# Vector steps of the first own sequence interleaved with the second sequence's first Newton iteration, its feed-forward one iteration later

## Chip, cores and metric

One Trainium2 chip, all 8 of its cores, one launch. Each core runs the same program on its own data. The metric is the device time in microseconds of the slowest core.

## What is computed

16 token sequences of 128 tokens go through one layer. The part around the change is, per sequence, 16 heads `h` with a 128x128 softmax matrix `K` each, whose inverse is approximated by six Newton steps, and a feed-forward block behind it:

```python
K = kernel_2; V = K.swapaxes(-1, -2) / jnp.max(jnp.sum(K, axis=-2))
for _ in range(6):
    KV = K @ V
    V = (0.25 * V) @ (13 * I - KV @ (15 * I - KV @ (7 * I - KV)))
X = kernel_1 @ V @ (kernel_3 @ values)          # 128 x 16 per head
h = h + X
a = layernorm(h)
y = bit_linear(silu(conv1d(bit_linear(a, w1))), w2)   # 8-bit rows, ternary weights
out = h + y
```

The scale of the inverse is the largest column sum over all 16 sequences, so every core goes through the scores of all 16.

## The kernel before

Each core does the front (embedding, layer norm, scores, exponentials) of all 16 sequences, in pairs, and keeps two as its **own** (`OWN` = 2). Only for its own two does it run the Newton iterations and the feed-forward block, the first (`b` = 0) and then the second (`b` = 1). Every engine has its order of work written out by hand; the engines meet at semaphores.

**Newton iterations.** The six steps are rewritten on an error matrix `E` per head, with `IT` = 5 full iterations. An iteration takes the 16 heads in `NG` = 4 groups of 4. `q_step` on TensorE squares `E` into PSUM bank `sc[:, g]`, `q_copy` on ScalarE moves the square to `Q` (the buffer `e_buf`), `w_step` on VectorE makes `W` (in `space`) out of `E` and `Q`, `p_step` on TensorE multiplies `Q` and `W` into the same bank, and `e_copy` on ScalarE writes the new `E`. TensorE does four groups of `q_step` and then four of `p_step`; while it works on one group, the copies of the one before run.

**Vector steps.** The sixth step is not done on matrices but on the 128x16 vectors `Y` of each head, padded to 32 columns: `LAST` = 4 passes in a row, each with two halves `j` (two groups, so eight heads, each). In a half, `rows_step` issues 8 products whose stationary operand has 32 columns, four of them beside each other in the array; `rows_copy` on ScalarE brings the result to `rows`; `cols_step` on TensorE turns it by two 128x128 transposes; `cols_copy` on VectorE makes the vectors `vec` of the next pass, or, in the last pass, subtracts from `h_own` and so writes `h2`, the input of the feed-forward block. A pass needs the `vec` of the pass before. `last_step(b)` issues them on TensorE behind the fifth iteration of `b`, in banks `sc`; the first `q_step` of `b` = 1 waits for the last `cols_copy` of `b` = 0.

**Feed-forward.** Its pieces for the first own sequence (`f` = 0) are put between the groups of the second one's iterations 0 to 4: statistics, norm and rounding on VectorE (`ff_stats`, `ff_norm`, `ff_round`) in iteration 0, `ff_inputs` and `ff_hidden` on TensorE and the convolution on VectorE in 1 and 2, `ff_silu`, `ff_pmax`, `ff_max`, `ff_scale2` and `ff_rows` in 3, `ff_scaled`, `ff_clipped`, `ff_rounded` and `ff_out` in 4. That of the second sequence runs alone at the end, with `keep_clock` products, whose results nobody reads, in TensorE's gaps.

Of the kernel before, what the change touches and what calls it, by code (L numbers as in the profile page):

```python
# [14 lines left out]
ALU = mybir.AluOpType  # L15
ACT = mybir.ActivationFunctionType
# [96 lines left out]
def lm_tower(nc, tok, head_emb, tail_emb, wcat, wq, wk, wv, bq, bk, bv,  # L113
             w1, w2, conv_w, conv_b, out):
    with ExitStack() as ctx:
# [86 lines left out]
        wscale = sb("wscale", [128, 2])  # L202
        h2 = sb("h2", [128, D])
        y_out = sb("y_out", [128, D])
# [211 lines left out]
        def vectors(b, s, j):  # L416

            return (LAST * b + s) * PAIRS + j + 1

        def place(queue, engine, n):  # L420
# [113 lines left out]
        def _(pe):  # L534
# [184 lines left out]
            def q_step(b, it, g):  # L719
                if it == 0:  # L720
                    pe.wait_ge(e0_ready, NG * b + g + 1)
                    if b > 0:
                        pe.wait_ge(cols_copied, vectors(b - 1, LAST - 1, g // 2))
                    elif g % 2 == 0:
                        pe.wait_ge(gy_copied, NOWN - 1 + g // 2)
                else:
                    pe.wait_ge(e_copied, NG * (IT * b + it - 1) + g + 1)
                for i in range(GH):
                    mm = pe.matmul(sc[:, g, i * L:(i + 1) * L], E[:, b, g, i, :], E[:, b, g, i, :], start=True, stop=True)  # L729
                mm.then_inc(q_ready, 1)  # L730
# [7 lines left out]
            def rows_step(b, s, j):  # L738

                if s == 0:  # L740
                    pe.wait_ge(e_copied, NG * (IT * (b + 1) - 1) + 2 * j + 2)
                else:
                    pe.wait_ge(cols_copied, vectors(b, s - 1, j))
                for g in (2 * j, 2 * j + 1):
                    v = Y[:, b, g, :, :] if s == 0 else vec[:, g, :, :]
                    for i in range(GH):
                        mm = pe.matmul(sc[VW * i:VW * (i + 1), g, 0:L], v[:, i, :], E[:, b, g, i, :], start=True, stop=True)  # L747
                mm.then_inc(rows_ready, 1)

            def cols_step(b, s, j):  # L750

                pe.wait_ge(rows_copied, vectors(b, s, j))
                for g in (2 * j, 2 * j + 1):
                    mm = pe.transpose(sc[:, g, L:2 * L], rows[:, g, :], ident[:, :])  # L754
                mm.then_inc(cols_ready, 1)

            def last_step(b):
# [51 lines left out]
            def ff_out(f):  # L809
                for c in range(HC):  # L810
                    if c % 4 == 0:
                        pe.wait_ge(act_q_ready, 2 * f + c // 4 + 1)
                    mm = pe.matmul(one2[:, 256:512], act_q[:, c, :], w2_q[:, c, :], start=(c == 0), stop=(c == HC - 1))
                mm.then_inc(y_ready, 1)
# [8 lines left out]
            for b in range(OWN):  # L823
                f = b - 1
                ff = f >= 0
                for it in range(IT):
                    for g in range(NG):
                        q_step(b, it, g)
                        if ff and (it, g) == (1, 3):
                            ff_inputs(f)  # L830
                        if not ff and it in (2, 3) and g == 3:
                            weight_sum(it - 2)
                    for g in range(NG):
                        p_step(b, it, g)
                        if ff and (it, g) == (1, 0):
                            ff_hidden(f)
                        if ff and (it, g) == (3, 1):
                            ff_max(f)
                        if ff and (it, g) == (3, 3):
                            ff_rows(f)  # L840
                        if ff and (it, g) == (4, 3):
                            ff_out(f)
                last_step(b)
            f = OWN - 1
            pe.wait_ge(cols_copied, vectors(f, LAST - 1, 0))
            keep_clock(16)
            ff_inputs(f)
# [12 lines left out]
        def _(sc_eng):  # L860
# [98 lines left out]
            def rows_copy(b, s, j):  # L959
                act_e.wait_ge(rows_ready, vectors(b, s, j))  # L960
                act_e.activation(rows[:, 2 * j:2 * j + 2, :], sc[:, 2 * j:2 * j + 2, 0:L], ACT.Copy,
                                 scale=1.0 if s < LAST - 1 else 0.25).then_inc(rows_copied, 1)
# [23 lines left out]
            for b in range(OWN):  # L986
                f = b - 1
                ff = f >= 0
                for it in range(IT):
                    for g in range(NG):  # L990
                        q_copy(b, it, g)
                        if ff and it == 3 and g < 2:
                            ff_silu(f, g)
                    if ff and it == 1:
                        ff_inputs(f)
                    for g in range(NG):
                        e_copy(b, it, g)
                    if ff and it == 3:
                        ff_rows(f)
                for s in range(LAST):  # L1000
                    for j in range(PAIRS):
                        rows_copy(b, s, j)
            f = OWN - 1
# [11 lines left out]
        def _(dve):  # L1015
# [294 lines left out]
            def cols_copy(b, s, j):  # L1310

                dve.wait_ge(cols_ready, vectors(b, s, j))
                two = slice(2 * j, 2 * j + 2)
                cols = sc[:, two, L:2 * L].rearrange("p g (i d) -> p g i d", i=GH)
                if s == 0:
# [3 lines left out]
                else:  # L1319
                    if j == 0:  # L1320
                        dve.wait_ge(hy_ready, b + 1)
                        if b > 0:

                            dve.wait_ge(y_copied, b)
                    for g in (2 * j, 2 * j + 1):
                        ins = dve.tensor_tensor(channels(h2[:, :], g), channels(h_own[:, b, :], g), by_tile(cols[:, g % 2]), ALU.subtract)
                ins.then_inc(cols_copied, 1)
# [11 lines left out]
            def ff_stats(f):  # L1339
                dve.wait_ge(cols_copied, vectors(f, LAST - 1, PAIRS - 1))  # L1340
                step(dve.bn_stats(stats2[:, :], h2[:, :]))
                done()
# [4 lines left out]
            def ff_norm(f):  # L1347

                done()
                dve.tensor_scalar(rstd2[:, 0:1], mv2[:, 1:2], LN_EPS, None, ALU.add).then_inc(ff_var_ready, 1)  # L1350
                step(dve.tensor_scalar(xh2[:, :], h2[:, :], mv2[:, 0:1], None, ALU.subtract))
                done()
# [84 lines left out]
            def ff_out(f):  # L1437
                dve.wait_ge(y_ready, f + 1)
                if f > 0:
                    dve.wait_ge(y_stored, 16 * f)  # L1440
                dve.scalar_tensor_tensor(out=y_out[:, :], in0=one2[:, 256:512], scalar=adeq[:, 1:2], in1=h2[:, :],
                                         op0=ALU.mult, op1=ALU.add).then_inc(y_copied, 1)
# [3 lines left out]
            for b in range(OWN):  # L1446
                f = b - 1
                ff = f >= 0
                for it in range(IT):
                    for g in range(NG):  # L1450
                        w_step(b, it, g)
                        if not ff:
                            continue
                        if (it, g) == (0, 0):
                            ff_stats(f)
                        if (it, g) == (0, 3):
                            ff_norm(f)
                            ff_round(f)
                        if (it, g) == (1, 3):
                            ff_dequant(f, 0)  # L1460
# [3 lines left out]
                            ff_conv(f, 0, 0)  # L1464
                        if (it, g) == (2, 2):
                            ff_conv(f, 0, 1)
                        if (it, g) == (2, 3):
                            ff_conv(f, 2, 0)
                            ff_conv(f, 2, 1)
                        if (it, g) == (3, 1):  # L1470
                            ff_pmax(f, 0)
                            ff_pmax(f, 1)
                        if (it, g) == (3, 3):
                            ff_scale2(f)
                        if (it, g) == (4, 1):
                            ff_scaled(f, 0)
                            ff_scaled(f, 1)
                        if (it, g) == (4, 3):
                            ff_clipped(0)
                            ff_clipped(1)  # L1480
                            ff_rounded(0)
                            ff_rounded(1)
                    if not ff and it == 0:
# [7 lines left out]
                    if not ff and it == IT - 1:  # L1491
# [5 lines left out]
                        ins.then_inc(taps_ready, 1)  # L1497
                if ff:
                    ff_out(f)
                for s in range(LAST):  # L1500
                    for j in range(PAIRS):
                        cols_copy(b, s, j)

            f = OWN - 1
            ff_stats(f)
            ff_norm(f)
            ff_round(f)
            ff_dequant(f, 0)
            ff_dequant(f, 1)
# [59 lines left out]
```

## Time and profile before

| | us |
|---|---|
| median of 3 runs (lowest, highest) | 268.47 (268.29, 268.84) |
| the profiled execution | 267.67 |
| its span on the slowest core, core 7 | 265.8 |
| TensorE busy on that core | 248.6 (94%) |
| VectorE, ScalarE, GpSimd busy | 196.6, 170.8, 60.3 |

The span runs from the first to the last instruction of a core; the execution's time has 1.9 us more around it. Matmuls are pipelined, so an engine that shows as busy may still be waiting between the products. An fp32 product appears as two records.

### The profile page before, as it was taken

The numbers are of one execution on the slowest core, as the hardware profiler recorded it, in microseconds if no ns is written. First come the engines' busy times: TensorE is split into PE (matmuls) and PEld (weight loads), VectorE is DVE, ScalarE is ACT, GpSimd is POOL, SyncE is SP. The second block draws the span as 40 slices with busy tenths as digits, with TensorE's granted clock in tenths as the row PEclk, the third lists the DMA queues.
The fourth block names the chain that finished last, engine by engine and source line by source line (L and its number), as shares of the span: only waits on it lengthen the run. The fifth ranks groups of instructions, "written<-read, shape, count | busy, mean of one in ns | idle before, by whom it ended". The sixth has DMA issues, their size and how long they took to land.

```text
span 265.8 us, 6457 instructions; the slowest of 8 cores (260.8 to 265.8 us)
## 1 busy us (share of the span) xinstructions
PE 248.6 (94%) x2467; PEld 211.3 (79%) x2467; DVE 196.6 (74%) x442; ACT 170.8 (64%) x659; POOL 60.3 (23%) x79
## 2 busy tenths in 40 slices
PE   8689798999899999999999999999999999999894
PEld 8578586777677787767777799999859999985792
DVE  6624799676879877887888587999847698674775
ACT  1211485698797959989998866666636668563050
POOL 6737787876101010116300000000000000000000
PEclk9989999999999999999999999999999999999999
DMA  3011200000000000000000630000000000000000
GB/s 80 4 41 45 66 4 5 3 4 2 4 2 1 2 0 4 0 2 4 0 2 0 195 126 2 0 2 0 2 0 2 4 0 2 0 2 20 2 1 20
DMA packets 5118, 4.38 MB, mean 16 GB/s; under 512 B 1980, under 2 KB 4832, under 8 KB 5088
## 3 DMA queue, kind: packets, MB, share of 16 engines
q1 hardware_dynamic: 3808, 3.83, 4.9%
q0 software_dynamic: 1280, 0.15, 0.5%
q8 instruction: 19, 0.31, 0.5%
q14 instruction: 11, 0.09, 0.1%
HBM read 6.19 MB, written 0.26 MB: 24 GB/s over the span
## 4 chain that ended last, share of the span: by engine, by line
PE 71%; ACT 11%; DVE 8%; issue 5%; another core or an unknown queue 2%; DMA 2%; SPq 0%; DVEq 0%
PE sc L735 13%; PE sc L729 13%; PE sc L628 9%; ACT e_buf L897 6%; PE pair L575 5%; PE one L639 5%; PE pair L598 3%; PE sc L747 3%; PE pair L669 2%; PE one L556 2%; PE sc L572 2%; DMA E<-in_wcat 2%; PE sc L754 2%; PE pair L572 2%
## 5 line engine op out<-in xcount | busy, mean ns | idle before, releaser
L897 ACT ACTIVATE e_buf<-sc,nmax 128x128 f32<-128x128 f32 x224 | 79.2, 411 | 3.1 <-DVE nmax L1143 3.0
L897 ACT ACTIVATION_READ_ACCUMULATOR e_buf<-sc,nmax 128x1 f32 x224 | 56.0, 251 | 0.0
L1143 DVE TENSOR_REDUCE nmax<-sc 128x8 f32<-128x1024 f32 x32 | 39.0, 1219 | 5.8 <-PE sc L628 3.0
L628 PE MATMUL sc<-qk_space 32*128 32x256 f32 x256 | 36.2, 399 | 2.7 <-ACT e_buf L897 1.6
L735 PE MATMUL sc<-space,e_buf 128*128 128x128 f32 x320 | 38.0, 276 | 0.2 <-DVE space L1300 0.2
L729 PE MATMUL sc<-E 128*128 128x128 f32 x320 | 37.5, 276 | 0.1
L735 PEld LDWEIGHTS sc<-space,e_buf 128*128 128x128 f32 x320 | 36.7, 192 | 0.4 <-DVE space L1300 0.4
L729 PEld LDWEIGHTS sc<-E 128*128 128x128 f32 x320 | 36.5, 192 | 0.5 <-DVE E L1269 0.3
L1300 DVE SCALAR_TENSOR_TENSOR space<-E,e_buf 128x512 f32<-128x512 f32 x40 | 27.2, 690 | 11.2 <-ACT e_buf L953 11.1
L957 ACT ACTIVATE E<-sc 128x512 f32<-128x512 f32 x40 | 23.9, 597 | 13.8 <-PE sc L735 13.7
L953 ACT ACTIVATE e_buf<-sc 128x512 f32<-128x512 f32 x40 | 23.9, 598 | 12.5 <-PE sc L729 12.5
L628 PEld LDWEIGHTS sc<-qk_space 32*128 32x128 f32 x256 | 22.6, 184 | 8.9 <-issue 6.2
L532 POOL TENSOR_TENSOR rstd<-rstd,half 128x1 f32<-128x1 f32 x2 | 1.2, 588 | 117.2 <-DVE rstd L1350 117.2
L575 PE MATMUL pair<-w_part,embT 128*128 128x256 f32 x132 | 18.8, 290 | 0.0
L639 PE MATMUL one<-e_buf,rz 128*32 128x128 f32 x448 | 18.0, 279 | 0.7 <-DVE rz L1158 0.7
L478 POOL DMA_INDIRECT space<-in_head_emb,idx_head x16 | 17.1, 1069 | 6.9 <-POOL tails L430 3.2
L639 PEld LDWEIGHTS one<-e_buf,rz 128*32 128x32 f32 x448 | 10.5, 109 | 9.6 <-issue 7.8
L484 POOL DMA_INDIRECT tails<-in_tail_emb,idx_tail x16 | 16.8, 1049 | 4.2 <-issue 4.2
L575 PEld LDWEIGHTS pair<-w_part,embT 128*128 128x128 f32 x132 | 16.5, 189 | 0.6 <-issue 0.5
L498 POOL TENSOR_TENSOR rstd<-rstd,half 128x2 f32<-128x2 f32 x8 | 5.8, 724 | 48.2 <-DVE rstd L1084 47.6
L598 PE MATMUL pair<-xT,w_part 128*128 128x256 f32 x96 | 13.4, 289 | 0.0
L598 PEld LDWEIGHTS pair<-xT,w_part 128*128 128x128 f32 x96 | 11.8, 188 | 1.6 <-issue 1.4
(203 smaller groups left out, 401.4 us busy)
## 6 DMA issues: line engine op xcount, KB each, us to landing
qk_space<-in_w SPq DMA_DIRECT2D x2, 1024.0 KB, 9.5
E<-in_wcat SPq DMA_DIRECT2D x1, 512.0 KB
space<-in_head_emb,idx_head POOLq DMA_INDIRECT x16, 3.2
tails<-in_tail_emb,idx_tail POOLq DMA_INDIRECT x16, 2.4
E<-in_wk SPq DMA_DIRECT2D x1, 256.0 KB, 2.7
E<-in_wq SPq DMA_DIRECT2D x1, 256.0 KB
E<-in_wv SPq DMA_DIRECT2D x1, 256.0 KB
out<-y_out SPq DMA_DIRECT2D x2, 128.0 KB, 2.2
```

The costliest lines, as they stand in the source:

```text
L478: nc.gpsimd.indirect_dma_start(out=emb[:, n, 0:HEAD_W], out_offset=None, in_=head_emb, in_offset=bass.IndirectOffsetOnAxis(ap=idx_head[:, ...
L575: mm = pe.matmul(h_of(p, part), embT[p % 2][x][:, c, cols], w_parts[y][:, c, :], start=(c == 0 and x + y == 0), stop=(c == 3 and y == 1))
L598: mm = pe.matmul(ps[:, t * PT:(t + 1) * PT], w_parts[x][:, at + c, t * 128:(t + 1) * 128], xT[y][:, c, :], start=(c == 0 and x + y == 0), ...
L628: mm = pe.matmul(sc[:, j, t * 2 * L:(t + 1) * 2 * L], qT[p % 3][r, t, i * L:(i + 1) * L], kT[p % 3][r, t, :, i * L:(i + 1) * L], start=Tru ...
L639: mm = pe.matmul(one1[CW * k:CW * (k + 1), o:o + L], row_window(at, h), e[:, h, :], start=(at == 0 and h < 4), stop=(at == NUNITS - 1), sk ...
L729: mm = pe.matmul(sc[:, g, i * L:(i + 1) * L], E[:, b, g, i, :], E[:, b, g, i, :], start=True, stop=True)
L735: mm = pe.matmul(sc[:, g, i * L:(i + 1) * L], Q[:, g, i, :], W[:, g, i, :], start=True, stop=True)
L897: ins = act_e.activation(e[:, h, :], sc[:, j, o:o + L], ACT.Exp, bias=nmax[:, at % 2, h:h + 1], accum_out=rsum[:, at % 2, h:h + 1])
L953: act_e.activation(Q[:, g, :, :], sc[:, g, :].rearrange("p (i l) -> p i l", i=GH), ACT.Copy).then_inc(q_copied, 1)
L957: act_e.activation(E[:, b, g, :, :], sc[:, g, :].rearrange("p (i l) -> p i l", i=GH), ACT.Copy, scale=0.25).then_inc(e_copied, 1)
L1143: dve.tensor_reduce(nmax[:, at % 2, :], sc[:, 2 * u:2 * u + 2, :].rearrange("p j (i l) -> p (j i) l", i=4), AX.X, ALU.max, negate=True).th ...
L1300: dve.scalar_tensor_tensor(out=W[:, g, :, :], in0=E[:, b, g, :, :], scalar=3.0, in1=Q[:, g, :, :], op0=ALU.mult, op1=ALU.add).then_inc(w_r ...
```

## The change

The vector steps of the first own sequence no longer stand between its fifth iteration and the second one's first. Their eight halves go one by one behind the groups of that iteration, as `vector_slot(b, k)`: behind group number `k` (four of `q_step`, then four of `p_step`) come `rows_step` of half `k` and `cols_step` of half `k - 1`; the last `cols_step` comes behind the first group of iteration 1. They use the two banks of `pair1` instead of `sc`. `h2` gets room for both sequences. All feed-forward pieces of `f` = 0 stand one iteration later; `ff_scaled`, `ff_clipped` and `ff_rounded` go between the passes of the second sequence's vector steps, `ff_rows` and its copy ahead of them, and `ff_out` behind them, on VectorE behind `ff_round` of the second sequence. There are 7 `keep_clock` products behind that `ff_out` on TensorE, where there were 16.

```diff
             def q_step(b, it, g):
                 if it == 0:
                     pe.wait_ge(e0_ready, NG * b + g + 1)
                     if b > 0:
-                        pe.wait_ge(cols_copied, vectors(b - 1, LAST - 1, g // 2))
+                        pe.wait_ge(e_copied, NG * (IT * b - 1) + g + 1)
...
+            def vector_slot(b, k):
+                if k < LAST * PAIRS:
+                    rows_step(b, *divmod(k, PAIRS))
+                if 0 < k <= LAST * PAIRS:
+                    cols_step(b, *divmod(k - 1, PAIRS))
...
                     for g in range(NG):
                         q_step(b, it, g)
-                        if ff and (it, g) == (1, 3):
+                        if ff and it == 0:
+                            vector_slot(f, g)
+                        if ff and (it, g) == (1, 0):
+                            vector_slot(f, 2 * NG)
+                        if ff and (it, g) == (2, 3):
                             ff_inputs(f)
...
                     for g in range(NG):
                         p_step(b, it, g)
-                        if ff and (it, g) == (1, 0):
+                        if ff and it == 0:
+                            vector_slot(f, NG + g)
+                        if ff and (it, g) == (2, 0):
                             ff_hidden(f)
-                        if ff and (it, g) == (3, 1):
+                        if ff and (it, g) == (4, 1):
                             ff_max(f)
-                        if ff and (it, g) == (3, 3):
+                        if ff and (it, g) == (4, 3):
                             ff_rows(f)
-                        if ff and (it, g) == (4, 3):
-                            ff_out(f)
-                last_step(b)
+            last_step(OWN - 1)
             f = OWN - 1
             pe.wait_ge(cols_copied, vectors(f, LAST - 1, 0))
-            keep_clock(16)
+            ff_out(f - 1)
+            keep_clock(7)
             ff_inputs(f)
...
@@ ScalarE
                     for g in range(NG):
                         q_copy(b, it, g)
-                        if ff and it == 3 and g < 2:
+                        if ff and it == 0:
+                            rows_copy(f, *divmod(g, PAIRS))
+                        if ff and it == 4 and g < 2:
                             ff_silu(f, g)
...
                     for g in range(NG):
                         e_copy(b, it, g)
-                    if ff and it == 3:
-                        ff_rows(f)
-                for s in range(LAST):
-                    for j in range(PAIRS):
-                        rows_copy(b, s, j)
+                        if ff and it == 0:
+                            rows_copy(f, *divmod(NG + g, PAIRS))
+            ff_rows(OWN - 2)
+            for s in range(LAST):
+                for j in range(PAIRS):
+                    rows_copy(OWN - 1, s, j)
...
@@ VectorE
+                        if ff and it == 0 and g > 0:
+                            cols_copy(f, *divmod(g - 1, PAIRS))
+                        if ff and (it, g) == (1, 0):
+                            cols_copy(f, *divmod(2 * NG - 1, PAIRS))
                         w_step(b, it, g)
...
+                    if ff and it == 0:
+                        for k in range(NG - 1, 2 * NG - 1):
+                            cols_copy(f, *divmod(k, PAIRS))
...
-                if ff:
-                    ff_out(f)
-                for s in range(LAST):
-                    for j in range(PAIRS):
-                        cols_copy(b, s, j)
+            for s in range(LAST):
+                for j in range(PAIRS):
+                    cols_copy(OWN - 1, s, j)
+                if s < PAIRS:
+                    ff_scaled(OWN - 2, s)
+                    ff_clipped(s)
+                elif s == PAIRS:
+                    ff_rounded(0)
+                    ff_rounded(1)
...
             ff_round(f)
+            ff_out(f - 1)
             ff_dequant(f, 0)
```

TensorE before, from the last `p_step` groups of the first own sequence (L735) to the first `q_step` groups of the second (L729); L747 is `rows_step`, L754 `cols_step`:

```order
L735 MATMUL sc<-space,e_buf 128x128 x16
L747 MATMUL sc<-E,Y 32x128 x16
L754 MATMUL sc<-ident,rows 128x128 x4
L747 MATMUL sc<-E,vec 32x128 x16
L754 MATMUL sc<-ident,rows 128x128 x4
...
L729 MATMUL sc<-E 128x128 x16
L735 MATMUL sc<-space,e_buf 128x128 x16
```

The same place after the change (L752 is now `p_step`, L746 `q_step`, L764 `rows_step`, L771 `cols_step`):

```order
L752 MATMUL sc<-space,e_buf 128x128 x16
L746 MATMUL sc<-E 128x128 x4
L764 MATMUL pair<-E,Y 32x128 x8
L746 MATMUL sc<-E 128x128 x4
L764 MATMUL pair<-E,Y 32x128 x8
L771 MATMUL pair<-ident,rows 128x128 x2
L746 MATMUL sc<-E 128x128 x4
L764 MATMUL pair<-E,vec 32x128 x8
L771 MATMUL pair<-ident,rows 128x128 x2
...
L752 MATMUL sc<-space,e_buf 128x128 x4
L764 MATMUL pair<-E,vec 32x128 x8
```

The block of vector steps between the two sequences is gone, and each group of four products of the second one's first iteration is followed by eight narrow products and two transposes.

VectorE before, at the end of the second sequence's iterations: `w_step` (L1300), `ff_scaled` (L1419), `ff_clipped` (L1430), `ff_rounded` (L1434), `ff_out` (L1441), then the `cols_copy` of the four passes (L1316, L1318, L1326):

```order
L1419 TENSOR_TENSOR space<-space,rowsc 128x512 x2
L1300 SCALAR_TENSOR_TENSOR space<-E,e_buf 128x512 x2
L1430 TENSOR_SCALAR space<-space 128x512 x2
L1434 TENSOR_SCALAR act_q<-space 128x512 x2
L1441 SCALAR_TENSOR_TENSOR y_out<-one2,adeq,h2 128x256
L1316 SCALAR_TENSOR_TENSOR vec<-Y,sc 128x256 x2
L1318 COPY vec<-sc 128x256 x4
L1326 TENSOR_TENSOR h2<-h_own,sc 128x2x32 x4
```

And after (`cols_copy` is L1348, L1350 and L1355, `ff_scaled` L1448, `ff_clipped` L1459, `ff_rounded` L1463):

```order
L1348 SCALAR_TENSOR_TENSOR vec<-Y,sc 128x256 x2
L1448 TENSOR_TENSOR space<-space,rowsc 128x512
L1459 TENSOR_SCALAR space<-space 128x512
L1350 COPY vec<-sc 128x256 x2
...
L1463 TENSOR_SCALAR act_q<-space 128x512 x2
L1355 TENSOR_TENSOR h2<-h_own,sc 128x2x32 x4
L1370 BN_STATS stats2<-h2 128x6
```

The scaling, clipping and rounding have moved out of the fifth iteration into the gaps between the passes, and `y_out` has gone from here to behind the second sequence's rounding.

## Rows read from the trace of the kernel before

**Rows 1.** Cores: span, mean granted TensorE clock.

```profile
core 0: 260.8 us, clock 0.999
...
core 7: 265.8 us, clock 0.992
```

**Rows 2.** Timeline of TensorE, core 7: start, length, line, tile, records [idle, releaser].

```profile
186.72 3.74 PE L735 MATMUL sc<-space,e_buf 128*128 128x128 f32 x32
190.38 1.40 PE L747 MATMUL sc<-E,Y 128*32 128x128 f32 x32
...
199.00 3.81 PE L729 MATMUL sc<-E 128*128 128x128 f32 x32
...
225.27 1.95 PE L735 MATMUL sc<-space,e_buf 128*128 128x128 f32 x16
...
227.71 2.05 PE L735 MATMUL sc<-space,e_buf 128*128 128x128 f32 x16 [0.16 <-DVE space L1300]
...
233.28 3.74 PE L735 MATMUL sc<-space,e_buf 128*128 128x128 f32 x32
236.85 1.04 PE L813 MATMUL one<-w_q,act_q 128*128 128x256 bf16 x8
237.82 1.08 PE L747 MATMUL sc<-E,Y 128*32 128x128 f32 x32
...
246.15 3.84 PE L538 MATMUL sc<-ones 128*128 128x128 f32 x32
250.08 0.28 PE L768 MATMUL one<-ident_b,a_q 128*128 128x128 bf16 x2
...
252.34 2.92 PE L788 MATMUL sc<-space 128*128 128x128 f32 x24 [0.43 <-DVE space L1381]
```

**Rows 3.** Timeline of VectorE, core 7, same columns, from 194 us to the end.

```profile
194.29 0.99 DVE L1318 COPY vec<-sc 128x256 f32<-128x256 f32 x2 [1.11 <-PE sc L754]
...
199.07 0.35 DVE L1326 TENSOR_TENSOR h<-h_own,sc 128x64 f32<-128x64 f32 x2 [0.22 <-PE sc L754]
...
237.93 0.48 DVE L1441 SCALAR_TENSOR_TENSOR y_out<-one,adeq,h 128x256 f32<-128x256 f32 x1 [0.91 <-PE one L813]
...
245.75 0.79 DVE L1326 TENSOR_TENSOR h<-h_own,sc 128x64 f32<-128x64 f32 x4 [1.24 <-PE sc L754]
...
251.50 1.29 DVE L1381 TENSOR_TENSOR space<-pair,rowsc 128x512 f32<-128x512 f32 x2 [1.48 <-PE pair L777]
...
259.36 0.69 DVE L1424 SCALAR_TENSOR_TENSOR space<-space,sc 128x512 f32<-128x512 f32 x1 [0.30 <-PE sc L807]
260.08 0.43 DVE L1430 TENSOR_SCALAR space<-space 128x512 f32<-128x512 f32 x1
```

**Rows 4.** Timeline of TensorE, core 7, three places of the front.

```profile
30.79 0.60 PE L556 MATMUL one<-ident,space 128*128 128x128 f32 x4
...
70.04 0.64 PE L639 MATMUL one<-e_buf,rz 128*32 128x128 f32 x16
70.61 1.56 PE L598 MATMUL one<-xT,w_part 128*128 128x256 f32 x11
...
150.78 0.66 PE L655 MATMUL one<-ident,S 128*128 128x128 f32 x4
```

**Rows 5.** Groups of core 7, 185 us to the end: records | busy us, mean ns | idle.

```profile
L1300 DVE SCALAR_TENSOR_TENSOR space<-E,e_buf 128x512 f32<-128x512 f32 x24 | 16.3, 689 | 8.2 <-ACT e_buf L953 8.2
...
L953 ACT ACTIVATE e_buf<-sc 128x512 f32<-128x512 f32 x23 | 13.7, 597 | 7.2 <-PE sc L729 7.2
...
L961 ACT ACTIVATE rows<-sc 128x256 f32<-128x256 f32 x16 | 6.1, 384 | 9.3 <-PE sc L747 9.1
```

**Rows 6.** Timelines of TensorE in the front, core 7 and then core 0.

```profile
11.76 3.06 PE L572 MATMUL sc<-E,G 128*128 128x256 f32 x8 [1.74 <-ACT G L871]
...
9.07 0.44 PE L556 MATMUL pair<-ident,space 128*128 128x128 f32 x2 [1.29 <-DVE space L423]
```

**Rows 7.** A stretch of core 7: length, busy by engine, granted clock (.50), DMA.

```profile
12.53:15.94 3.41, 3.41 (x13) 2.86 (x12) 0.86 (x2) 0.00 (x0) 2.77 (x3) 0.50 0.04 4
```

More of the change, by code:

```diff
@@ L202, in lm_tower @@
         wscale = sb("wscale", [128, 2])
-        h2 = sb("h2", [128, D])
+        h2 = sb("h2", [128, OWN, D])
         y_out = sb("y_out", [128, D])
@@ L418, in vectors, with y_at, rows_of, cols_of @@
             return (LAST * b + s) * PAIRS + j + 1
+        def y_at(f):
+            return sc[:, 1, 0:D] if f < OWN - 1 else one2[:, 256:512]
+        def rows_of(b, g):
+            return pair1[:, g // 2, (g % 2) * L:(g % 2 + 1) * L] if b < OWN - 1 else sc[:, g, 0:L]
+        def cols_of(b, g):
+            return pair1[:, g // 2, (2 + g % 2) * L:(3 + g % 2) * L] if b < OWN - 1 else sc[:, g, L:2 * L]
+        def rows_pair(b, j):
+            return pair1[:, j, 0:2 * L].rearrange("p (g l) -> p g l", g=2) if b < OWN - 1 else sc[:, 2 * j:2 * j + 2, 0:L]
+        def cols_pair(b, j):
+            return pair1[:, j, 2 * L:4 * L].rearrange("p (g l) -> p g l", g=2) if b < OWN - 1 else sc[:, 2 * j:2 * j + 2, L:2 * L]
         def place(queue, engine, n):
@@ L746, in rows_step @@
                     for i in range(GH):
-                        mm = pe.matmul(sc[VW * i:VW * (i + 1), g, 0:L], v[:, i, :], E[:, b, g, i, :], start=True, stop=True)
+                        mm = pe.matmul(rows_of(b, g)[VW * i:VW * (i + 1), :], v[:, i, :], E[:, b, g, i, :], start=True, stop=True)
                 mm.then_inc(rows_ready, 1)
@@ L753, in cols_step @@
                 for g in (2 * j, 2 * j + 1):
-                    mm = pe.transpose(sc[:, g, L:2 * L], rows[:, g, :], ident[:, :])
+                    mm = pe.transpose(cols_of(b, g), rows[:, g, :], ident[:, :])
                 mm.then_inc(cols_ready, 1)
+            def vector_slot(b, k):
[3 more added lines that the diff above has]
+                    cols_step(b, *divmod(k - 1, PAIRS))
             def last_step(b):
@@ L812, in ff_out @@
                         pe.wait_ge(act_q_ready, 2 * f + c // 4 + 1)
-                    mm = pe.matmul(one2[:, 256:512], act_q[:, c, :], w2_q[:, c, :], start=(c == 0), stop=(c == HC - 1))
+                    mm = pe.matmul(y_at(f), act_q[:, c, :], w2_q[:, c, :], start=(c == 0), stop=(c == HC - 1))
                 mm.then_inc(y_ready, 1)
@@ L960, in rows_copy @@
                 act_e.wait_ge(rows_ready, vectors(b, s, j))
-                act_e.activation(rows[:, 2 * j:2 * j + 2, :], sc[:, 2 * j:2 * j + 2, 0:L], ACT.Copy,
+                act_e.activation(rows[:, 2 * j:2 * j + 2, :], rows_pair(b, j), ACT.Copy,
                                  scale=1.0 if s < LAST - 1 else 0.25).then_inc(rows_copied, 1)
@@ L991, in _ @@
                         q_copy(b, it, g)
-                        if ff and it == 3 and g < 2:
+                        if ff and it == 0:
+                            rows_copy(f, *divmod(g, PAIRS))
+                        if ff and it == 4 and g < 2:
                             ff_silu(f, g)
-                    if ff and it == 1:
+                    if ff and it == 2:
                         ff_inputs(f)
@@ L1313, in cols_copy @@
                 two = slice(2 * j, 2 * j + 2)
-                cols = sc[:, two, L:2 * L].rearrange("p g (i d) -> p g i d", i=GH)
+                cols = cols_pair(b, j).rearrange("p g (i d) -> p g i d", i=GH)
                 if s == 0:
@@ L1321, in cols_copy @@
                         dve.wait_ge(hy_ready, b + 1)
-                        if b > 0:
-                            dve.wait_ge(y_copied, b)
                     for g in (2 * j, 2 * j + 1):
-                        ins = dve.tensor_tensor(channels(h2[:, :], g), channels(h_own[:, b, :], g), by_tile(cols[:, g % 2]), ALU.subtract)
+                        ins = dve.tensor_tensor(channels(h2[:, b, :], g), channels(h_own[:, b, :], g), by_tile(cols[:, g % 2]), ALU.subtract)
                 ins.then_inc(cols_copied, 1)
@@ L1340, in ff_stats @@
                 dve.wait_ge(cols_copied, vectors(f, LAST - 1, PAIRS - 1))
-                step(dve.bn_stats(stats2[:, :], h2[:, :]))
+                step(dve.bn_stats(stats2[:, :], h2[:, f, :]))
                 done()
@@ L1350, in ff_norm @@
                 dve.tensor_scalar(rstd2[:, 0:1], mv2[:, 1:2], LN_EPS, None, ALU.add).then_inc(ff_var_ready, 1)
-                step(dve.tensor_scalar(xh2[:, :], h2[:, :], mv2[:, 0:1], None, ALU.subtract))
+                step(dve.tensor_scalar(xh2[:, :], h2[:, f, :], mv2[:, 0:1], None, ALU.subtract))
                 done()
@@ L1440, in ff_out @@
                     dve.wait_ge(y_stored, 16 * f)
-                dve.scalar_tensor_tensor(out=y_out[:, :], in0=one2[:, 256:512], scalar=adeq[:, 1:2], in1=h2[:, :],
+                dve.scalar_tensor_tensor(out=y_out[:, :], in0=y_at(f), scalar=adeq[:, 1:2], in1=h2[:, f, :],
                                          op0=ALU.mult, op1=ALU.add).then_inc(y_copied, 1)
@@ L1453, in _ @@
                             continue
-                        if (it, g) == (0, 0):
+                        if (it, g) == (1, 0):
                             ff_stats(f)
-                        if (it, g) == (0, 3):
+                        if (it, g) == (1, 3):
                             ff_norm(f)
                             ff_round(f)
-                        if (it, g) == (1, 3):
+                        if (it, g) == (2, 3):
                             ff_dequant(f, 0)
@@ L1464, in _ @@
                             ff_conv(f, 0, 0)
-                        if (it, g) == (2, 2):
+                        if (it, g) == (3, 2):
                             ff_conv(f, 0, 1)
-                        if (it, g) == (2, 3):
+                        if (it, g) == (3, 3):
                             ff_conv(f, 2, 0)
                             ff_conv(f, 2, 1)
-                        if (it, g) == (3, 1):
+                        if (it, g) == (4, 1):
                             ff_pmax(f, 0)
                             ff_pmax(f, 1)
-                        if (it, g) == (3, 3):
+                        if (it, g) == (4, 3):
                             ff_scale2(f)
[L1475 to L1482, printed above, removed]
+                    if ff and it == 0:
+                        for k in range(NG - 1, 2 * NG - 1):
+                            cols_copy(f, *divmod(k, PAIRS))
                     if not ff and it == 0:
```

## Prediction, made before the changed kernel ran

> **What bounds the kernel now.** I read the cores first: the slowest is 5 us behind the fastest [rows 1], but runs the same program, so that what the change saves late in the program it saves on every core. Then TensorE's timeline on core 7. In a plain iteration, 32 records take 233.28 to 236.85, so one starts every 0.112 us, and the last lasts 3.74 - 31 x 0.112 = 0.27 us [rows 2]. No product waits there; VectorE and ScalarE spend 0.69 and 0.60 us on a group of 0.89 us [rows 5]. The Newton iterations are TensorE's. The vector steps are not: four passes of products, copy, transposes and copy in a ring, which keep TensorE from the second sequence. The products of iteration five that begin at 186.72 would give way to new ones at 190.29 (+3.57, as above), and the second sequence begins at 199.00 [rows 2]: **8.71 us** for 128 narrow product records and 16 transposes. This is the stretch that the change fills.
>
> **What it removes.** The 8.71 us.
>
> **What it adds there.** Eight halves inside an iteration. A half has the same shape as the column sum of the front (16 records, 32 columns wide): from the first of its records to the first full product behind it 70.61 - 70.04 = 0.57 us [rows 4], and nothing was waited for. Going from full to narrow costs too: the last record of L813 starts at 236.85 + 1.04 - 0.27 = 237.62, and the first narrow one at 237.82, 0.20 us later instead of 0.11 [rows 2]. Behind a return to full width the pipeline starts up again: four transposes take 0.66 us there and 0.60 elsewhere [rows 4], so the second comes 0.17 instead of 0.11 us behind the first; and after a stop 16 full records take 2.05 instead of 1.95 [rows 2], 0.10 more.
>
> A slot with both steps adds 0.20 (in) + 0.57 (narrow products and out) + 0.17 + 0.11 (two transposes) - 0.11 (the ordinary step that the switch replaces) = 0.94 us. There are seven. The first has no transposes: 0.20 + 0.57 + 0.10 - 0.11 = 0.76. The ninth has only transposes among full products: 0.22. Sum 0.76 + 6.58 + 0.22 = **7.56 us**. So the ring of 8.71 us becomes 7.56 us of TensorE's own time, and only **1.15 us** is won: what was waiting goes, but there are 16 changes of width, where a pass had two and four passes eight.
>
> Two pages of the Trainium skill pull apart here. "TensorE: Matmul & The Clock Gate" (Part 2) says that TensorE loads weights ahead, under running products; by that a switch would be hidden, which is the first rival below. "TensorEngine Tiling (Array Packing)" (Key Properties) says that changing the tiling mode drains the engine; by that each of the 16 switches is paid, as in the sum. The trace agrees with the second: 0.20 instead of 0.11 us with nothing awaited.
>
> **Does the interleaved ring fit?** A slot lasts 0.89 + 0.94 = 1.83 us. VectorE has 0.69 + 0.50 in it (half of the 0.99 at 194.29), ScalarE 0.60 + 0.38 [rows 3, 5]. A half is needed again two slots, 3.66 us, later; before, a whole pass of both halves took 8.62 / 4 = 2.2 us [rows 2]. That leaves over a microsecond, so I count no wait.
>
> **The end of the second sequence.** Before, `ff_out` stands ahead of its vector steps: from the end of the products (236.85) to the last `h2` (245.75 + 0.79) 9.69 us. The first sequence, without it, took from 190.29 to 199.07 + 0.35, 9.13 us [rows 2, 3]. Win **0.56 us**. `ff_rows`, one transpose, leaves the stream of full products for a place where TensorE waits for ScalarE's last copy: win **0.11**. Its ScalarE copy comes ahead of the first `rows_copy`; the first half then runs late, but the second decides the end of a pass, and I count nothing. `ff_scaled` and `ff_clipped` go into VectorE's gap of 1.11 us between passes; such a pair takes 260.08 + 0.43 - 259.36 = 1.15 us [rows 3]: **-0.04**, twice. The two rounding steps are shorter than the gap.
>
> **The tail.** `ff_out`'s 8 products and 7 clock products (14 records) replace 32 records between 246.15 and 250.08; the next thing waits for VectorE's `a_q` in any case [rows 2]. TensorE then idles some 3.93 - 8 x 0.11 - 14 x 0.11 - 0.2 = 1.3 us, which is free if its clock stays up. VectorE's own `ff_out`, 0.48 us, lies in a gap of 1.48 us ahead of L1381 [rows 3]; without that cover it would cost 0.48. The feed-forward pieces that move by one iteration meet the same neighbours one iteration later, including the idle of 0.16 us and the restart at 227.71 [rows 2]; zero.
>
> **Sum:** 1.15 + 0.56 + 0.11 - 0.08 = 1.74 us. The profiled execution of 267.67 would take 265.9; it lies 0.8 below the median, and 268.47 - 1.74 = **266.7 us**. Bounds of the one price that no row shows in place, the switch between these very products: if it is hidden, a half costs 16 records, (0.64 - 0.27) + 0.11 = 0.48, and 0.22 for the transposes, 5.6 us in all, a win of 3.1 there and 3.7 in all, 264.8. If every return to `q_step` or `p_step` restarts as at 227.71, 7 x 0.10 more, a win of 1.0, 267.5. I take the value between, since the rows at L639 and L813 are the same shapes.
>
> **Rivals.**
>
> *The switches hide behind the queue* (264.8, as just worked out). For it: the semaphores waited for are long set. Against it: they were set at 70 us and at 237.6 too, and the gap was 0.20. 12%.
>
> *The loop waits.* Three in-order queues are now woven into each other; a late `cols_copy` holds `w_step` behind it and so a later `p_step`. If a slot takes as long as a pass did, 2.2 instead of 1.83 us, eight slots give back 3.0 us: 1.2 us slower, 269.7. If half of that, 268.2, no change. For it: VectorE and ScalarE never had to serve two rings at once. Against it: 0.6 us of slack on the busier one in each slot. 10%, half of it on the slow side.
>
> *The clock falls in the tail (the slower one).* In the front, core 7's TensorE sat idle for 1.74 us [rows 6], and the next stretch of 3.4 us ran at 0.50, that is 1.2 instead of 2.4 GHz [rows 7]. Core 0 sat idle for 1.29 us in the same place [rows 6] and its mean stayed at 0.999 [rows 1]. The tail gets an idle of about 1.3 us where clock products ran, with two short waits for ScalarE and VectorE behind it. At half clock the products on the way to the end (L788 alone 2.92 us [rows 2]; with the shorter ones ahead and behind I put them at 4, an estimate from that row) take twice as long: at worst 4 us more, 270.7. It decides from the point where more than 1.7 us of products run at half speed; one stretch like core 7's, 3.4 us long, costs at most 1.7 and gives 268.4, no change. 12%, a third of it slower.
>
> *Something smaller:* the tail of the second sequence gains nothing, because the inserted VectorE steps delay both halves: then 1.15 + 0.11 - 0.3 = 1.0 won, 267.5. This lies in the main case's range.
>
> **How the numbers follow.** Forecast 66%, with a range of its own of 265.9 to 267.6. The rivals hold 12, 10 and 12%. The range leaves out the hidden switches below and the truly slower ends of the other two above: 264.9 to 268.5, about two in ten outside. Within 0.2%, 0.54 us, of the time before counts as no change, about what a measurement of this kernel can tell: faster 0.78 (66 + 12), same 0.12, slower 0.10, the last two from the clock and the waiting loop with a little of the main case's upper end.
>
> **What would show it.** In the changed kernel's timeline the groups of the second sequence's first iteration should follow each other every 1.83 us, from the first `q_step` to iteration 1 about 14.5 us; narrow products 0.20 us behind full ones. No idle with a releaser on VectorE or ScalarE inside that stretch. From the last `p_step` to the last `h2` 9.1 to 9.3 us. An idle of 1.3 us ahead of L792 and a clock of 1.00 behind it. I am wrong if slots of 1.5 us or less appear (switches hidden), if slots hold waits, or if products in the tail start every 0.22 us.

## The result and the profile after

The changed kernel is faster: 268.26 us median of 22 runs (265.25 to 276.81) against 268.88 of the kernel before. Medians and ranges in this document are of all runs; ratios leave out the executions in a slower state that every kernel falls into at times, and the profiles of two later kernels (no clock products, and the change once more) are of such executions. The ratio is 0.9946, 95% interval 0.9923 to 0.9970. That is 1.45 us, of 1.74 forecast. The profiled execution took 268.17 us, its slowest core's span is 266.4 us.

The slowest core's span says little about the change, because the cores start their late part at different times. The same stretch of program on each core says more: from the start of the last products of the first own sequence's fifth iteration to the end of the last product of all.

| | us of that stretch, by core 0 to 7 |
|---|---|
| before | 76.43 on all (76.42 to 76.44) |
| after | 74.58, **75.94**, 74.58, 74.57, 74.56, 74.58, 74.56, **76.15** |

Six cores gain 1.85 us. Cores 1 and 7 gain 0.49 and 0.28, and core 7 is the slowest core of this execution.

The timeline of TensorE on core 7 after the change, columns as in [rows 2]; L752 is `p_step`, L746 `q_step`, L764 and L771 the narrow products and transposes:

```profile
187.54 3.74 PE L752 MATMUL sc<-space,e_buf 128*128 128x128 f32 x32
191.11 1.06 PE L746 MATMUL sc<-E 128*128 128x128 f32 x8
192.10 0.65 PE L764 MATMUL pair<-E,Y 128*32 128x128 f32 x16
192.67 1.16 PE L746 MATMUL sc<-E 128*128 128x128 f32 x8
193.76 0.64 PE L764 MATMUL pair<-E,Y 128*32 128x128 f32 x16
194.34 0.44 PE L771 MATMUL pair<-ident,rows 128*128 128x128 f32 x2
194.61 1.06 PE L746 MATMUL sc<-E 128*128 128x128 f32 x8
195.60 0.64 PE L764 MATMUL pair<-E,vec 128*32 128x128 f32 x16
...
203.79 1.06 PE L752 MATMUL sc<-space,e_buf 128*128 128x128 f32 x8
204.78 0.64 PE L764 MATMUL pair<-E,vec 128*32 128x128 f32 x16
205.36 0.44 PE L771 MATMUL pair<-ident,rows 128*128 128x128 f32 x2
205.63 1.06 PE L746 MATMUL sc<-E 128*128 128x128 f32 x8
206.52 0.38 PE L771 MATMUL pair<-ident,rows 128*128 128x128 f32 x2
206.74 2.84 PE L746 MATMUL sc<-E 128*128 128x128 f32 x24
...
236.37 0.27 PE L831 MATMUL one<-ident,ainv 128*128 128x128 f32 x1
236.58 1.29 PE L764 MATMUL sc<-E,Y 128*32 128x128 f32 x32
...
244.99 1.05 PE L837 MATMUL sc<-w_q,act_q 128*128 128x256 bf16 x8
245.87 1.73 PE L555 MATMUL sc<-ones 128*128 128x128 f32 x14
249.06 0.28 PE L792 MATMUL one<-ident_b,a_q 128*128 128x128 bf16 x2 [1.46 <-DVE a_q L1400]
...
249.82 1.07 PE L801 MATMUL pair<-aT,w_q 128*128 128x128 bf16 x16 [0.36 <-ACT aT L995]
251.31 4.49 PE L812 MATMUL sc<-space 128*128 128x128 f32 x24 [0.43 <-DVE space L1410]
```

Groups follow each other every 1.84 us (193.76 to 195.60), no row between 191.11 and 206.74 carries an idle, and the narrow products start 0.20 us behind the full ones: 191.11 + 1.06 - 0.27 = 191.90 to 192.10. The interleaved stretch is as it was worked out.

The tail is not, on this core. The convolution products L812 take 4.49 us here and 4.28 on core 1; before they took 2.92 [rows 2], and so they do on the six other cores. Stretches of core 7 around them: length, busy of TensorE, weight load, VectorE, ScalarE and GpSimd, granted clock, DMA share, GB/s:

```profile
247.60:249.06 1.46, 0.00 (x1) 0.01 (x1) 1.34 (x6) 0.00 (x0) 0.00 (x0) 1.00 0.00 0
249.06:251.19 2.13, 1.46 (x19) 1.10 (x19) 1.05 (x3) 0.55 (x2) 0.00 (x0) 1.00 0.17 62
251.19:254.60 3.41, 3.29 (x15) 3.32 (x16) 2.65 (x8) 2.25 (x6) 0.00 (x0) 0.50 0.01 2
254.60:258.02 3.42, 3.42 (x32) 3.38 (x31) 1.16 (x3) 1.27 (x4) 0.00 (x0) 1.00 0.00 0
```

TensorE sits idle for 1.46 us, then works with two short waits, and then the clock is granted at 0.50, 1.2 instead of 2.4 GHz, for 3.41 us. That is the shape of core 7's front [rows 6, 7]. Core 0, which kept its clock in the kernel before, did not wait like that: its 1.29 us [rows 6] lie ahead of an earlier product, L556, and ahead of L572, where core 7 idled for 1.74 us, it idled for 0.24:

```profile
10.19 1.99 PE L572 MATMUL sc<-E,G 128*128 128x256 f32 x8 [0.24 <-ACT G L871]
```

VectorE around the second sequence's vector steps, core 7, the answer to [rows 3]:

```profile
238.85 0.42 DVE L1348 SCALAR_TENSOR_TENSOR vec<-Y,sc 128x256 f32<-128x256 f32 x1 [0.15 <-PE sc L771]
239.19 0.68 DVE L1448 TENSOR_TENSOR space<-space,rowsc 128x512 f32<-128x512 f32 x1
239.90 0.43 DVE L1459 TENSOR_SCALAR space<-space 128x512 f32<-128x512 f32 x1
240.37 0.42 DVE L1350 COPY vec<-sc 128x256 f32<-128x256 f32 x1
240.95 0.42 DVE L1350 COPY vec<-sc 128x256 f32<-128x256 f32 x1 [0.15 <-PE sc L771]
...
245.15 0.35 DVE L1355 TENSOR_TENSOR h<-h_own,sc 128x64 f32<-128x64 f32 x2 [0.22 <-PE sc L771]
...
248.91 0.48 DVE L1470 SCALAR_TENSOR_TENSOR y_out<-sc,adeq,h 128x256 f32<-128x256 f32 x1
250.47 1.29 DVE L1410 TENSOR_TENSOR space<-pair,rowsc 128x512 f32<-128x512 f32 x2 [1.08 <-PE pair L801]
```

The inserted pair (0.68 and 0.43) fills the gap, the first half's copy follows at once, and the second half's still waits 0.15 us for its transposes. From the end of the full products (236.37) to the last `h2` (245.15 + 0.35) are 9.13 us, as in the first sequence before. `y_out` lies where VectorE had idled.

### The profile page after: what moved, and what is told of

Read it like the earlier page. It is cut to its first block, busy times and chain, and to the rows that moved or that the text cites. A ratio compares the mean times of both kernels' runs of the same rounds, so it can differ in the third digit from the quotient of the medians.

```text
span 266.4 us, 6422 instructions; the slowest of 8 cores (259.6 to 266.4 us)
## 1 busy us (share of the span) xinstructions
PE 247.1 (93%) x2449; PEld 210.8 (79%) x2449; DVE 197.5 (74%) x442; ACT 170.7 (64%) x659; POOL 60.6 (23%) x79
## 4 chain that ended last, share of the span: by engine, by line
PE 75%; ACT 9%; DVE 8%; issue 6%; DMA 1%; ACTq 0%; DVEq 0%
PE sc L752 13%; PE sc L746 13%; PE sc L645 10%; ACT e_buf L926 6%; PE pair L592 5%; PE one L656 5%; PE pair L615 3%; PE pair L686 2%; PE sc L764 2%; PE pair L764 2%; PE sc L812 2%; PE one L573 2%; PE pair L589 1%; PE sc L589 1%; PE pair L612 1%
## 5 line engine op out<-in xcount | busy, mean ns | idle before, releaser
L752 PE MATMUL sc<-space,e_buf 128*128 128x128 f32 x320 | 38.5, 276 | 0.2 <-DVE space L1332 0.2
L746 PE MATMUL sc<-E 128*128 128x128 f32 x320 | 38.2, 276 | 0.1
L746 PEld LDWEIGHTS sc<-E 128*128 128x128 f32 x320 | 36.8, 192 | 0.5 <-DVE E L1301 0.3
L752 PEld LDWEIGHTS sc<-space,e_buf 128*128 128x128 f32 x320 | 36.9, 192 | 0.4 <-DVE space L1332 0.4
L592 PE MATMUL pair<-w_part,embT 128*128 128x256 f32 x132 | 19.9, 301 | 0.0
L495 POOL DMA_INDIRECT space<-in_head_emb,idx_head x16 | 17.8, 1115 | 6.9 <-POOL tails L447 3.2
L592 PEld LDWEIGHTS pair<-w_part,embT 128*128 128x128 f32 x132 | 17.6, 200 | 0.7 <-issue 0.7
```

The lines of the kernel that those rows point to most:

```text
L495: nc.gpsimd.indirect_dma_start(out=emb[:, n, 0:HEAD_W], out_offset=None, in_=head_emb, in_offset=bass.IndirectOffsetOnAxis(ap=idx_head[:, ...
L592: mm = pe.matmul(h_of(p, part), embT[p % 2][x][:, c, cols], w_parts[y][:, c, :], start=(c == 0 and x + y == 0), stop=(c == 3 and y == 1))
L752: mm = pe.matmul(sc[:, g, i * L:(i + 1) * L], Q[:, g, i, :], W[:, g, i, :], start=True, stop=True)
```

## The experiments

Two questions were open. Is it the number of changes of width that makes the interleaved stretch as long as it is? And does the idle in the tail let the clock fall, or is it the store of the first `y_out`, which also runs there now? The first four kernels ran on one chip, the last three on another. "The stretch" is always that of the table above, read core by core from one profile. The third to the fifth and the last have 13 clock products, like the first.

**Clock products 13 instead of 7.**

```diff
             ff_out(f - 1)
-            keep_clock(7)
+            keep_clock(13)
```

> The changed kernel with 13 instead of 7 clock products behind the first sequence's ff_out; nothing else. In the changed kernel TensorE sat idle for 1.46 us ahead of L792 on every core, and on two of eight cores (1 and 7) the convolution products L812 took 4.28 and 4.49 us instead of 2.92. Six more products of 0.22 us each leave an idle of about 0.1 us. Theory A (the idle lets the clock fall): L812 takes 2.92 us on all eight cores, and from the first narrow product of the interleaved stretch to the end of the last product all cores take the 70.0 us that six of them took before. Theory B (the y_out store, which now runs in the tail, slows the products): the store still runs there, so some core still shows 4 us or more. Time by A: 1.85 us under the kernel before (0.993), by B as the changed kernel (0.995).

Core 7 of this run, TensorE:

```profile
242.83 1.05 PE L837 MATMUL sc<-w_q,act_q 128*128 128x256 bf16 x8
243.72 3.07 PE L555 MATMUL sc<-ones 128*128 128x128 f32 x26
246.89 0.28 PE L792 MATMUL one<-ident_b,a_q 128*128 128x128 bf16 x2
...
249.15 2.92 PE L812 MATMUL sc<-space 128*128 128x128 f32 x24 [0.43 <-DVE space L1410]
```

L812 takes 2.92 us on all eight cores, and the stretch of the table above is 74.56 to 74.59 us on all of them. The store runs as before: over the 2.13 us from L792 to L812 the DMA share is 0.17 in both kernels. Theory A (the idle) stands and B (the store) falls. The other four profiles with 13 products, on both chips, agree: L812 takes 2.92 us on all of their cores too, 40 of 40. 266.64 us against 269.53, a ratio of 0.9856 (0.9809 to 0.9904), which is more than the stretch explains; the end of this section comes back to it.

**No clock products there.**

```diff
             ff_out(f - 1)
-            keep_clock(7)
```

> The changed kernel without the 7 clock products behind the first sequence's ff_out. The idle ahead of L792 grows from 1.46 to about 3.0 us. Theory A (idle lets the clock fall): L812 takes over 4 us on most or all cores, the slowest core is 1.4 to 1.6 us longer than in the run with 13 products, and the time comes to within 0.4 us of the kernel before. Theory B (the store slows the products): as many slow cores as in the changed kernel, two of eight, and its time.

Core 2 of this run, TensorE:

```profile
239.19 1.05 PE L837 MATMUL sc<-w_q,act_q 128*128 128x256 bf16 x8
243.25 0.40 PE L792 MATMUL one<-ident_b,a_q 128*128 128x128 bf16 x2 [3.01 <-DVE a_q L1399]
...
244.12 1.89 PE L801 MATMUL pair<-aT,w_q 128*128 128x128 bf16 x16 [0.26 <-ACT aT L994]
246.03 4.73 PE L812 MATMUL sc<-space 128*128 128x128 f32 x24
```

The idle is 3.01 us, and all eight cores are slowed: L812 takes 3.52 to 4.73 us, the hidden layer L801 up to 1.89 instead of 1.07, and the stretch 75.59 to 76.90 us, 1.0 to 2.3 more than with 13 products. Where L812 took less than 4 us, the hidden layer ahead of it had already paid, so "over 4 us" was the wrong mark; that all cores fall was right. It holds beyond this profile: in the table at the end of this section even the fastest core is 1.5 us longer than with 13 products. 268.79 us, ratio 0.9950 (0.9913 to 0.9987).

**The interleaving alone undone.**

```diff
-                        if ff and it == 0:
-                            vector_slot(f, g)
...
-            last_step(OWN - 1)
+                last_step(b)
```

> The interleaving alone is undone: the vector steps of the first own sequence stand in one block between its fifth iteration and the second one's first, as in the kernel before; the later feed-forward, its pieces in the gaps of the second sequence's vector steps, and 13 clock products stay. If the terms of the sum hold, the 8.7 us between the two sequences are back, the 0.6 to 0.7 us at the second sequence's vector steps stay won: about 0.65 us under the kernel before (0.9975), and 1.15 to 1.2 us over the run with 13 clock products. If the win came from elsewhere in the moved feed-forward, this kernel is as fast as that run.

TensorE, core 7:

```profile
187.34 3.74 PE L752 MATMUL sc<-space,e_buf 128*128 128x128 f32 x32
191.01 1.40 PE L764 MATMUL pair<-E,Y 128*32 128x128 f32 x32
...
199.50 3.74 PE L746 MATMUL sc<-E 128*128 128x128 f32 x32
...
206.64 3.74 PE L746 MATMUL sc<-E 128*128 128x128 f32 x32
```

The block is back: 199.50 - 187.34 - 3.57 = 8.59 us. The stretch takes 75.56 to 75.58 us on all cores: 0.99 us more than interleaved, 0.86 less than before. So the interleaving is worth 0.99 here, where 1.15 to 1.2 were expected, and the rest 0.86, where 0.65 were. The 0.2 between them are in the block and just behind it (from 187.34 to the next iteration at 206.64 19.30 us, where before 186.72 to 206.22 took 19.50): 0.12 in the block, whose results lie in `pair1`, so that the second sequence's first product need not wait for the last `cols_copy`, and 0.07 in the products behind it (3.74 us instead of 3.81 [rows 2]). That the banks are the cause was not tested by itself. 267.79 us, ratio 0.9927 (0.9891 to 0.9963).

**Whole passes instead of halves.** Half as many changes of width.

```diff
             def vector_slot(b, k):
-                if k < LAST * PAIRS:
-                    rows_step(b, *divmod(k, PAIRS))
-                if 0 < k <= LAST * PAIRS:
-                    cols_step(b, *divmod(k - 1, PAIRS))
+                s, odd = divmod(k, 2)
+                for j in range(PAIRS):
+                    if odd:
+                        cols_step(b, s, j)
+                    else:
+                        rows_step(b, s, j)
...
@@ VectorE, ahead of w_step
-                        if ff and it == 0 and g > 0:
-                            cols_copy(f, *divmod(g - 1, PAIRS))
+                        if ff and it == 0 and g % 2 == 1:
+                            for j in range(PAIRS):
+                                cols_copy(f, g // 2, j)
```

> Interleaved in whole passes instead of halves: behind groups 0, 2, 4 and 6 of the iteration the narrow products of both halves of a pass, behind groups 1, 3, 5 and 7 the four transposes; 13 clock products. Same products, half as many changes of width (8 instead of 16). If each change costs TensorE about 0.1 us over the ordinary step, with a restart behind it: a pass adds 0.20 + 0.37 + 0.11 + 0.37 + 0.20 + 0.10 - 0.11 = 1.24 us of narrow products and 0.44 of transposes, four passes 6.7 instead of 7.6 us, so 0.85 us under the run with 13 clock products and 2.7 under the kernel before (0.990), if no copy comes late. If the slots were as long as they were because of waits in the ring, the doubled load on one slot makes waits visible and nothing is won.

TensorE, core 7:

```profile
190.91 1.06 PE L746 MATMUL sc<-E 128*128 128x128 f32 x8
191.89 1.08 PE L764 MATMUL pair<-E,Y 128*32 128x128 f32 x32
192.90 1.16 PE L746 MATMUL sc<-E 128*128 128x128 f32 x8
193.90 0.60 PE L771 MATMUL pair<-ident,rows 128*128 128x128 f32 x4
194.34 1.06 PE L746 MATMUL sc<-E 128*128 128x128 f32 x8
...
204.62 3.74 PE L746 MATMUL sc<-E 128*128 128x128 f32 x32
```

A pass with its two groups takes 194.34 - 190.91 = 3.43 us, 1.64 more than two groups alone, where 1.68 were expected; no row has an idle. The stretch is 73.54 to 73.58 us on all cores, 1.02 under the kernel with 13 clock products, where 0.85 were expected, and **2.87 under the kernel before**. 265.66 us against 269.53, ratio 0.9823 (0.9772 to 0.9874).

**Twice as many changes.** In a slot, four narrow products, a transpose, four narrow products, a transpose.

```diff
+                for n in range(2):
+                    g, go = 2 * j + n, 2 * jo + n
...
+                    mm = pe.transpose(cols_of(b, go), rows[:, go, :], ident[:, :])
```

> The kernel with 13 clock products, each slot of the interleaved iteration cut once more: four narrow products, one transpose, four narrow products, one transpose, where eight narrow products and two transposes stood. Same products and copies, 30 instead of 16 changes of width. If each change costs TensorE about 0.1 us over an ordinary step, a slot grows from 0.94 to between 1.06 and 1.16 us, the stretch by 0.8 to 1.5 us, and from the start of the fifth iteration's last products to the end of the last product a core takes 75.4 to 76.1 us instead of 74.6. If the count of changes does not matter, 74.6.

TensorE, core 3 (the slowest of this run):

```profile
196.54 0.43 PE L789 MATMUL pair<-E,vec 128*32 128x128 f32 x8
196.89 0.33 PE L792 MATMUL pair<-ident,rows 128*128 128x128 f32 x1
197.06 1.06 PE L746 MATMUL sc<-E 128*128 128x128 f32 x8
...
199.18 1.06 PE L752 MATMUL sc<-space,e_buf 128*128 128x128 f32 x8
```

A group with its slot takes 199.18 - 197.06 = 2.12 us instead of 1.84, and the stretch 76.59 to 76.61 us on all cores: 2.02 us more for 14 more changes, 0.14 each. The direction is as expected, the size is over the 0.8 to 1.5 that I gave: a change costs 0.14 us, not 0.1. 269.36 us against 269.28, ratio 0.9970 (0.9917 to 1.0023), which shows no difference: with this many changes the interleaving has nothing left, and its stretch is 1.03 us longer than with the vector steps in one block.

**The changed kernel and whole passes again, side by side.**

> The changed kernel itself on the same chip as the runs beside it, 7 clock products. 74.6 us from the start of the fifth iteration's last products to the end of the last product on the cores whose convolution products take 2.92 us, 1.4 to 1.6 us more where the clock fell, which by the first profile is on about two of eight. Time between 0.993 and 0.997 of the kernel before, by how often a slow core falls.

> Whole passes and 13 clock products once more, beside the changed kernel on one chip: 73.6 us on every core for that stretch, 2.87 under the kernel before, so a ratio of 0.989 if the cores' different starts even out, and 0.4 to 0.7 percent under the changed kernel.

The changed kernel: 268.51 us against 269.28, ratio 0.9920 (0.9873 to 0.9968). In its profile four of eight cores have slow convolution products (3.63 to 4.25 us) and a stretch of 75.71 to 75.92 us; the other four have 74.58 or 74.59. That is more cores than the two of eight expected, and less on each of them: 1.1 to 1.3 us, not 1.4 to 1.6. Whole passes: 265.72 us, ratio 0.9863 (0.9813 to 0.9913), 73.56 to 73.58 us on all cores. The intervals of the two ratios overlap; the stretches do not.

The times of all these kernels carry the front, out of which some cores come late, by 4 us or more, in one run and not in another. The fastest core of each run is hardly touched by that, and in the changed kernel it is mostly one whose clock did not fall in the tail; medians of its span over the executions that the ratios go by agree with the stretches to about 0.3 us:

| | fastest core, us | against before | by the stretch (most cores) |
|---|---|---|---|
| first chip: before | 260.6 | | |
| 13 clock products | 258.7 | -1.9 | -1.85 |
| none | 260.2 | -0.4 | -0.8 to +0.5 |
| block | 259.6 | -1.0 | -0.86 |
| whole passes | 257.7 | -2.9 | -2.87 |
| second chip: before | 260.7 | | |
| twice as many changes | 260.55 | -0.15 | +0.17 |
| the change | 258.95 | -1.75 | -1.85, four cores -0.5 to -0.7 |
| whole passes | 257.6 | -3.1 | -2.87 |

On the first chip the ratios say more than the stretches: 3.9 us for 1.85 with 13 clock products, 2.0 for 0.86 with the block, 4.8 for 2.87 with whole passes. Their intervals leave out the 0.993, 0.9975 and 0.990 that were expected. The rest must lie ahead of the stretch, in the late cores of the front; why they came earlier in these runs than in those of the kernel before was not followed up. The profiles show one thing that goes with it: in all nine, every core whose stretch starts later than 185 us had a granted clock of 0.50 for at least 3.41 us in the front as well.

## Why the prediction was right, and where it was not

- **The block that goes, 8.71 us:** right; undone, it comes back with 8.59.
- **The price of a slot, 0.94 us:** measured 1.84 - 0.89 = 0.95. The whole of it, from the fifth iteration's products to the second sequence's iteration 1: before 206.22 - 186.72 = 19.50; after 205.63 - 187.54 + 0.22 for the last transposes = 18.31. Won 1.19, forecast 1.15.
- **That the changes of width are what is paid:** shown from both sides, 1.02 us less with 8 of them and 2.02 more with 30. The first rival, hidden switches, is out. The weight loads of TensorE on core 7 show it too: the first load for the full products at 191.11 starts at 191.00, ahead of them, but at a change of width the load starts only with its product, at 192.10 and 192.67. The Trainium skill's "TensorEngine Tiling (Array Packing)" (Key Properties) says that changing the tiling mode drains the engine. The trace agrees, with 0.20 us to the next product instead of 0.11.
- **No wait in the loop:** right; TensorE waits for nothing in the interleaved stretch. The waits of VectorE and ScalarE there are for TensorE, but for one of 0.34 us, in which VectorE waits for ScalarE's first copy. The second rival is out.
- **The second sequence's vector steps, 0.56 + 0.11:** right, 9.13 us as forecast. The 0.08 charged for the inserted VectorE steps was not paid, since the second half, which has 0.15 us to spare, decides.
- **The tail, "free if its clock stays up":** this is the step that failed. I gave the falling clock 12% and put it at the worst end beside the forecast; it came on two of eight cores in one profile and four of eight in another. The mean clocks of the other executions say that this is the usual case. Cores 0 to 3 start early; core 1, whose clock fell in the tail of the profile, has a mean of 0.990 there, the other three have 0.996 or more. Over the 17 executions that the ratio goes by, these four cores have 0.991 or less in 34 of 68 cases, with a median span of 260.8 us instead of 259.35, and in 16 of the 17 at least one of them does. In the six executions with 13 clock products, first chip, it is none of 24. Two readings misled me: the idle was 1.46 us, not 1.3, and core 0's 1.29 us, which I took for the nearest case because its clock held, was not at the same place as core 7's 1.74, and had only 0.24 us of idle behind it where the tail has 0.36 and 0.43. Where the clock falls it costs 1.1 to 1.6 us, inside the 1.7 that I gave one such stretch. The time is that of the slowest of eight cores, so a chance per core counts several times; I treated it as one chance.
- **The sum:** 1.74 us forecast, 1.85 measured on cores whose clock stayed, 0.3 to 0.7 of it left on those where it fell. The measured ratio, 1.45 us with an interval of 0.8 to 2.1, is that of the slowest core, in which both are mixed with the late starts; that it comes near the forecast is in part luck. As a time, the 268.26 us lie inside the range of 264.9 to 268.5, but above the 265.9 to 267.6 of the forecast itself and beside the 268.4 of the clock rival; the kernel before, measured along with it, took 268.88 us and not 268.47.

## What to carry to other kernels

Work that waits in a ring can be hidden between the products of the engine that bounds the kernel, but it then costs that engine its own time: count the changes of array width, not only the products, and put what is narrow together as far as the ring's slack allows. Size a filler that keeps the clock up by the idle that the edit leaves, and look at every core: here six more products of 0.22 us brought the idle from 1.46 to 0.10 us, kept the clock on all 40 cores profiled, and were worth 1.1 to 1.6 us on the cores that had fallen. No number between 7 and 13 was run.

## What was not expected of the hardware

An idle of 1.46 us, with waits of 0.36 and 0.43 us shortly behind it, was followed by a granted clock of 0.50 on six of sixteen cores of two profiles and on none of the other ten, with the same program at the same place; an idle of 3.01 us was on eight of eight. Which cores it hits differs between runs, and what decides it on a core was not settled.

Changes between full and 32-column products added up evenly: 1.02 us for 8 fewer is 0.13 each, 2.02 us for 14 more is 0.14 each, although the added ones stand around a single transpose between two sets of four narrow products.
